# Two heads in the row halves of TensorE's array, with PSUM divided anew, in a transformer layer

### What is the reference?

```python
def attn(x):                                   # 16 heads of 16
    q, k, v = split(x @ W_exp + b_exp)         # each to heads of 16
    scores = q @ k.T * 16 ** -0.5              # causal: keys after the query get -1e10
    return (softmax(scores) @ v) @ W_comp + b_comp
def ffn(x):                                    # w_* are integers, times 1/127; hidden 768
    return (silu(x @ wg.T) * (x @ wu.T)) @ wd.T
x = x + attn(layernorm(x))
x = x + ffn(layernorm(x))
```

### What was edited?

Each head now has its own 48 rows of q and k: heads 0 and 2 of a unit at partition 0, heads 1 and 3 at partition 64, with the two rows for the maximum behind q, and no zero rows. A pair's two score matmuls have 48 or 50 rows each, one in either half of the array, and each goes into a PSUM bank of its own. The ring is two slots of two banks, and an event takes two heads; one VectorE reduction reads both banks, except in the masked diagonal blocks, which keep one instruction per head. The exponentials use three single banks in turn, one ScalarE instruction per head. The loads into SBUF are 12 instead of 9 per chunk and carry the same bytes, and the weight transposes at the start of `attend` use the three score banks.

```diff
-PAIR = 2 * HD
-ROWS = 3 * PAIR
+HALF = P // 2
+ROWS = 3 * HD
 ROWSM = ROWS + 2
+TERMS = ((0, 0), (0, 1), (1, 0))
 VW = 32
 JU = sum(CT * (c + 1) for c in range(QC))
 STEPS_BEFORE = [sum(CT * (a + 1) for a in range(c)) for c in range(QC + 1)]
 LEAD = 22
-QK_LOADS, V_LOADS = 9 * 16, 16
+QK_LOADS, V_LOADS = 12 * 16, 16
 PRING = 8
-RING = 3
+RING = 2
+SCORES = 3
 NEG = -1.0e30
-W_FIRST = 20
+W_FIRST = 10
...
-        self.q = sbuf(nc, ctx, f"q_sb{b}", [P, UH, S], F32R)
-        self.k = sbuf(nc, ctx, f"k_sb{b}", [P, PAIRS, S], F32R)
+        self.qk = sbuf(nc, ctx, f"qk_sb{b}", [P, 2, PAIRS, S], F32R)
...
+    def q(self, h, rows, toks):
+        at = HALF * (h % 2)
+        return self.qk[at:at + rows, 0, h // 2, toks]
...
+    def max_rows(self, h, toks):
+        at = HALF * (h % 2) + ROWS
+        return self.qk[at:at + 2, 0, h // 2, toks]
...
+        for r, term in enumerate(TERMS):
+            for x, part in enumerate(term):
+                rows = qk_scratch[part, bass.ds(x * D + g * (UH * HD), UH * HD), toks].rearrange(
+                    "(pair e r) t -> e r pair t", e=2, r=HD)
+                for e in range(2):
+                    row = HALF * e + HD * r
+                    sp.dma_start(self.qk[row:row + HD, x, :, here].bitcast(F32), rows[e]).then_inc(self.loaded[c], 16)
...
-                    pool.memset(unit0.q[0:ROWS, h].bitcast(F32), 0.0).then_inc(q_zero, 1)
+            inverse_deviation(0)
+            pool.memset(unit0.qk[:, 1].bitcast(F32), 1.0).then_inc(k_ones, 1)
...
-        events = []
+        groups = []
         for t in range(CT):
-            events += [("scores", c, t, (h,), x) for h in range(UH) for x in range(c)]
-
-            n = {0: UH, 1: 2 if c else 1}.get(t, 1)
-            events += [("scores", c, t, tuple(range(h, h + n)), c) for h in range(0, UH, n)]
-        at = [len(events) * i // (CT * (c + 1)) for i in range(CT * (c + 1) + 1)]
-        steps += [events[lo:hi] for lo, hi in zip(at, at[1:])]
+            groups += [[("scores", c, t, (h + e,), x) for e in range(2)] for x in range(c) for h in range(0, UH, 2)]
+            if c and t < 2:
+                groups.append([("scores", c, t, (e, e + 2), c) for e in range(2)])
+            else:
+                groups += [[("scores", c, t, (h + e,), c) for e in range(2)] for h in range(0, UH, 2)]
+        at = [len(groups) * i // (CT * (c + 1)) for i in range(CT * (c + 1) + 1)]
+        steps += [groups[lo:hi] for lo, hi in zip(at, at[1:])]
...
+        ring = [ctx.enter_context(nc.psum_tensor(f"ring{i}", [P, 2, CH], F32)) for i in range(RING)]
+        score_ps = banks(nc, ctx, "score_ps", SCORES)
...
+        def before_in_bank(n):
+
+            return n - SCORES if n >= SCORES else max(m for m in range(HU) if m % SCORES == n) - HU
...
-                    for pair in range(PAIRS):
-                        n = PAIRS * j + pair
-                        act.wait_ge(scores_full, s * (PAIRS * JU) + (n + 1))
-                        if pair == 0:
+                    for h in range(UH):
+                        n = UH * j + h
+                        act.wait_ge(scores_full, s * HU + (n + 1))
+                        if h == 0:
                             act.wait_ge(pv_done, s * JU + (j + 1))
-                        act.activation(probs[:, n % PRING, :, lo:CH], score_ps[pair][:, :, lo:CH], ACT.Exp,
+                        act.activation(probs[:, n // 2 % PRING, h % 2, lo:CH], score_ps[n % SCORES][:, lo:CH], ACT.Exp,
                                        scale=SCALE).then_inc(probs_done, 1)
...
+                        for e, (_, event) in enumerate(group):
+                            h = event[3][0]
+                            mm = dve.tensor_tensor_reduce(unread[:, k % RING, e, 0:n], slot[:, e, 0:n], consts.mask[:, CH - n:CH], 1.0, NEG,
+                                                          ALU.add, ALU.max, part_max[:, c % 2, h, t, x:x + 1])
+                        mm.then_inc(ring_free, 1)
+                    elif len(heads) == 1:
+                        dve.tensor_reduce(part_max[:, c % 2, heads[0] - 1:heads[0] + 1, t, x], slot[:], AX.X, ALU.max
+                                          ).then_inc(ring_free, 1)
                     else:
-                        dve.tensor_reduce(part_max[:, c % 2, heads[0]:heads[-1] + 1, t, x],
-                                          bank[:, 0:len(heads) * n].rearrange("p (h q) -> p h q", q=n), AX.X, ALU.max
+                        dve.tensor_reduce(part_max[:, c % 2, :, t, x].rearrange("p (h e) -> p e h", e=2),
+                                          slot[:, :, 0:len(heads) * n].rearrange("p e (h q) -> p e h q", q=n), AX.X, ALU.max
...
-                    for e, h in enumerate(heads):
-                        mm = pe.matmul(bank[:, e * n:(e + 1) * n], q[0:ROWS, h, q_at:q_at + P],
-                                       keys[0:ROWS, h // 2, x * CH:x * CH + n], start=(e == 0), stop=True,
-                                       skip_group_check=True)
+                    for e, (_, event) in enumerate(group):
+                        _, _, t, heads, x = event
+                        q_at = c * CH + t * P
+                        n = P * (t + 1) if x == c else CH
+                        for i, h in enumerate(heads):
+                            mm = pe.matmul(slot[:, e, i * n:(i + 1) * n], ops[b].q(h, ROWS, slice(q_at, q_at + P)),
+                                           ops[b].k(h, ROWS, slice(x * CH, x * CH + n)), start=(i == 0), stop=True,
+                                           skip_group_check=True)
                     if x == c and len(heads) > 1:
-                        last_keys = bank[:, 0:len(heads) * n].rearrange("p (h k) -> p h k", k=n)[:, :, n - P:n]
-                        mm = pe.matmul(last_keys, consts.ident_r[:], consts.mask_r[:, None, :].to_broadcast([P, len(heads), P]),
-                                       start=False, stop=True, skip_group_check=True)
+                        for e in range(2):
+                            last_keys = slot[:, e, 0:len(heads) * n].rearrange("p (h k) -> p h k", k=n)[:, :, n - P:n]
+                            mm = pe.matmul(last_keys, consts.ident_r[:], consts.mask_r[:, None, :].to_broadcast([P, len(heads), P]),
+                                           start=False, stop=True, skip_group_check=True)
...
-                n = PAIRS * (before[c] + jj) + pair
+                n = UH * (before[c] + jj) + 2 * pair
                 lo = P * max(0, jj - CT * c)
-                pe.wait_ge(probs_done, s * (PAIRS * JU) + (n - PAIRS + 1 + SC))
+                pe.wait_ge(probs_done, s * HU + (max(before_in_bank(n), before_in_bank(n + 1)) + 1 + SC))
                 for e in range(2):
-                    mm = pe.matmul(score_ps[pair][:, e, lo:CH], ops[b].k[0:ROWSM, pair, jj * P:(jj + 1) * P],
-                                   ops[b].q[0:ROWSM, 2 * pair + e, c * CH + lo:(c + 1) * CH], start=True, stop=True)
-                mm.then_inc(scores_full, 1)
+                    h = 2 * pair + e
+                    pe.matmul(score_ps[(n + e) % SCORES][:, lo:CH], ops[b].k(h, ROWSM, slice(jj * P, (jj + 1) * P)),
+                              ops[b].q(h, ROWSM, slice(c * CH + lo, (c + 1) * CH)), start=True, stop=True
+                              ).then_inc(scores_full, 1)
...
                     scores(s, b, c, jj, 1)
-                    fills(now[1:3])
+                    fills(now[1:2])
                     if len(pending) > LAG:
                         weigh(*pending.pop(0))
-                    fills(now[3:])
+                    fills(now[2:])
...
```

More of the change, by code:

```diff
@@ L96, in __init__, with k @@
         self.v_loaded = [ctx.enter_context(nc.semaphore(f"v_loaded{b}_{c}")) for c in range(QC)]
+    def q(self, h, rows, toks):
+        at = HALF * (h % 2)
+        return self.qk[at:at + rows, 0, h // 2, toks]
+    def k(self, h, rows, toks):
+        at = HALF * (h % 2)
+        return self.qk[at:at + rows, 1, h // 2, toks]
+    def max_rows(self, h, toks):
+        at = HALF * (h % 2) + ROWS
+        return self.qk[at:at + 2, 0, h // 2, toks]
     def load(self, sp, qk_scratch, v_scratch, g, c):
@@ L139, in project @@
         xT_lo = sbuf(nc, ctx, "xT_lo", [P, 2, KD, CH], F32R)
-        qk_now = [unit1.q[:, 2 * b:2 * b + 2, :].rearrange("p x (m t) -> p x m t", m=QKT) for b in range(2)]
+        qk_now = [unit1.qk[:, b].rearrange("p x (m t) -> p x m t", m=QKT) for b in range(2)]
         qk_hi, qk_lo = [[qk_now[b][:, part] for b in range(2)] for part in range(2)]
@@ L156, in project @@
         mask_zero, mask_made, rounded = sem("mask_zero"), sem("mask_made"), sem("rounded")
-        q_zero, k_ones, v_zero, v_ones = sem("q_zero0"), sem("k_ones0"), sem("v_zero0"), sem("v_ones0")
+        k_ones, v_zero, v_ones = sem("k_ones0"), sem("v_zero0"), sem("v_ones0")
         block = ctx.enter_context(nc.Block())
@@ L226, in _ @@
             pool.wait_ge(mask_made, 1)
-            for n in range(2):
-                inverse_deviation(n)
```

(97 more changed lines are left out.)

12 lines of the change are left out of this document (1 added, 11 removed).

### Where does the old version spend its time?

One profiled execution on the slowest core, in us unless ns is written; L12 is line 12 of the kernel. 1 busy time (PEld: TensorE's weight loads), 2 busy tenths in 40 slices (PEclk: granted clock), 3 DMA queues, 4 the chain that ended last, 5 costly groups with the idle time before them and its releaser, 6 DMA issues. The chain is left out here.

```text
span 1343.1 us, 24119 instructions
## 1 busy us (share of the span) xinstructions
PE 1266.8 (94%) x7352; PEld 805.0 (60%) x7352; DVE 981.9 (73%) x2036; ACT 694.3 (52%) x882; POOL 189.6 (14%) x327
## 2 busy tenths in 40 slices
PE   3996899999999999999999999999999969999998
PEld 2884555555555555555555555555554358888887
DVE  6875988788888877888887788888784045665553
ACT  2331456656656664665665566566657723333332
POOL 4101430010010001001000100100110021211100
PEclk9996899999999997999999799999999979999999
DMA  2799133024005103300410320040000121111100
GB/s 74 284 304 281 17 60 60 6 52 72 6 9 91 32 2 61 65 6 15 93 22 3 64 61 6 21 94 16 2 9 6 42 72 47 47 47 47 47 16 32
DMA packets 134254, 76.90 MB, mean 57 GB/s; under 512 B 89600, under 2 KB 113152, under 8 KB 134144
## 3 DMA queue, kind: packets, MB, share of 16 engines
q1 hardware_dynamic: 134144, 75.53, 22.1%
HBM read 45.62 MB, written 29.36 MB: 56 GB/s over the span
## 5 line engine op out<-in xcount | busy, mean ns | idle before, releaser
L610 ACT ACTIVATE probs<-score_ps 128x1024 f32<-128x1024 f32 (+3 forms) x640 | 543.2, 894 | 344.6 <-PE score_ps L718 343.0
L640 DVE TENSOR_REDUCE part_max<-ring 128x1 f32<-128x512 f32 (+2 forms) x848 | 550.0, 686 | 102.6 <-PE ring L696 63.6
L696 PE MATMUL ring<-k_sb,q_sb 96*128 96x512 f32 (+3 forms) x1280 | 444.2, 401 | 18.8 <-PEq L123 11.9
L718 PE MATMUL score_ps<-q_sb,k_sb 98*128 98x512 f32 (+3 forms) x1280 | 380.9, 381 | 5.8 <-issue 5.5
L696 PEld LDWEIGHTS ring<-k_sb,q_sb 96*128 96x128 f32 x1280 | 240.5, 195 | 186.7 <-DVE part_max L640 99.3
L738 PE MATMUL out_ps<-probs,v_sb 128*32 128x512 f32 (+3 forms) x2560 | 302.6, 546 | 1.1 <-POOL probs L569 1.1
L718 PEld LDWEIGHTS score_ps<-q_sb,k_sb 98*128 98x128 f32 x1280 | 227.9, 193 | 120.3 <-ACT probs L610 67.5
L569 POOL TENSOR_SCALAR_AFFINE_SELECT probs<-probs 128x256 f32<-128x256 f32 x256 | 103.4, 408 | 793.5 <-ACT probs L610 790.7
L636 DVE CUSTOM_DVE_ANT_0 unread<-ring,mask 128x384 bf16<-128x384 f32 (+2 forms) x288 | 164.2, 599 | 44.0 <-PE ring L696 40.7
L738 PEld LDWEIGHTS out_ps<-probs,v_sb 128*32 128x32 f32 x2560 | 50.8, 108 | 104.0 <-issue 72.6
L959 ACT ACTIVATE silu<-g_ps 128x512 f32<-128x512 f32 x48 | 28.6, 596 | 114.0 <-PE u_ps L1094 114.0
(11 more groups left out here) (105 smaller groups left out, 1212.0 us busy)
## 6 DMA issues: line engine op xcount, KB each, us to landing
qk_scratch<-q_sb SPq DMA_DIRECT2D x32, 512.0 KB, 5.2
q_sb<-qk_scratch SPq DMA_DIRECT2D x192, 64.0 KB, 2.7
k_sb<-qk_scratch SPq DMA_DIRECT2D x96, 128.0 KB, 2.9
xt<-in_L_attn_x SPq DMA_DIRECT2D x8, 512.0 KB, 3.7
v_scratch<-v_sb SPq DMA_DIRECT2D x8, 512.0 KB, 5.9
v_sb<-v_scratch SPq DMA_DIRECT2D x32, 128.0 KB, 3.4
ctx_scratch<-ctx_out SPq DMA_DIRECT2D x32, 128.0 KB, 2.0
ctx_now<-ctx_scratch SPq DMA_DIRECT2D x8, 512.0 KB, 3.9
```

Of the source, the lines that this page charges most:

```text
L610: act.activation(probs[:, n % PRING, :, lo:CH], score_ps[pair][:, :, lo:CH], ACT.Exp, scale=SCALE).then_inc(probs_done, 1)
L640: dve.tensor_reduce(part_max[:, c % 2, heads[0]:heads[-1] + 1, t, x], bank[:, 0:len(heads) * n].rearrange("p (h q) -> p h q", q=n), AX.X, ...
L696: mm = pe.matmul(bank[:, e * n:(e + 1) * n], q[0:ROWS, h, q_at:q_at + P], keys[0:ROWS, h // 2, x * CH:x * CH + n], start=(e == 0), stop=Tr ...
L718: mm = pe.matmul(score_ps[pair][:, e, lo:CH], ops[b].k[0:ROWSM, pair, jj * P:(jj + 1) * P], ops[b].q[0:ROWSM, 2 * pair + e, c * CH + lo:(c ...
```

### How long did it take before?

| | |
|---|---|
| Time, median of 3 runs | 1348.35 us (1347.86 to 1356.4) |
| Span of the profiled execution | 1343.1 us |
| Busy over the span | TensorE 1266.8 us (94%), VectorE 981.9 (73%), ScalarE 694.3 (52%), GpSimd 189.6 (14%) |
| Stretch 330 to 460 us, within `attend` | TensorE 129.80 us busy, VectorE 107.94, ScalarE 79.66, granted clock 1.00 |
| Last stretch, 980 to 1343 us | TensorE 336.50 us busy, VectorE 185.68, ScalarE 148.05, granted clock 0.97 |
| ScalarE's copies of `out_ps` that close the third and fourth chunk of one unit | start at 350.79 and 395.90 us |
| The first and last such copy of the kernel | 181.7 and 1069.4 us |

### Did it help?

The edit cost 2.7% of the run time.

| | before | after |
|---|---|---|
| Median | 1349.01 us (4 runs, 1347.86 to 1356.4) | 1400.17 us (4 runs, 1382.14 to 1437.41) |
| Ratio | | 1.0273 (95% interval 1.0201 to 1.0345) |
| Span of the profiled execution, mean granted clock | 1343.1 us, 0.970 | 1405.5 us, 0.878 |

The change makes the kernel slower. The four times after go with TensorE's mean granted clock: 1382.14 us at 0.902, 1393.13 at 0.890, 1407.21 at 0.878 (the profiled one) and 1437.41 at 0.850.

The account below looks back on a forecast made before the run. TensorE bounds the attention stage before (busy 129.8 of 130 us), the three-bank loop full steps after. Full and diagonal steps save about 6 us a unit, 48 us over eight, off 1348: 1300 us, 1245 to 1352 in 8 of 10.

Parts of the forecast that it names:

- the sum: Whole kernel: 24 x 0.05 + 16 x 0.3, about 6 us saved per unit; eight units 48 us, off 1348.
- The row halves run together: Attention steps: if both halves run together, score and ring matmuls cost half, about 0.85 us less TensorE work a step.
- ScalarE and VectorE: Each step: four exponentials of 0.55 us replace two of 0.97; two maxima of 0.686 become one of 1.2; neither fills it.
- The loop through three score banks: Full step: second score pair waits for first head's exponential; loop of 2.9 us, so most TensorE time saved becomes waiting.
- The diagonal steps: 16 steps of each unit: the loop's terms are shorter, some 2.35 us a step instead of 2.65.
- The last unit: No separate term: all eight units counted alike, with 40 steps and about 6 us saved in each.
- The clock: No term for it in the prediction; most of the TensorE time saved was said to turn into waiting.
- The way to the other side: Three banks and two ring slots starve ScalarE and VectorE; 0.1 us more a step, 1380 us; slower by over 1%: 0.12.

### Why was the prediction wrong?

The forecast was 1300 us (1245 to 1352), 48 us faster than before; measured were 1400.17 us, 51 us slower. The main cause of the measured outcome is TensorE's granted clock, which cost some 60 us: with the clock held up the kernel took 1335.78 us, and its steps at the full clock add up to about 1341, by the estimate below. The other 40 of the 100 us between forecast and result lie in the sum itself, which made the saving at the full clock too large.

That the clock is the main cause rests on three things.

- The four times of the changed kernel go with it: 1382.14 us at a mean clock of 0.902, up to 1437.41 at 0.850, against 1349.01 before with 0.970 in the profiled run. By an estimate from spans and mean clocks, the slowest run spends 160 us more at half speed than the fastest and is 55 us longer, 0.35 us for each. A step of 4.49 us at half clock instead of 2.94 loses the same share.
- In the profiled run (1405.5 us, before 1343.1), two stretches with half speed from about 745 to 860 us and 1073 to 1140 us hold 59.3 of the 62.4 us that it lost, and some 8 of these at most have another cause.
- With extra matmuls put into the places where TensorE waits, whose results only repeat others or are never read, it took 1335.78 us, 0.990 of the kernel before (0.9868 to 0.9931), at clocks of 0.946 to 0.954. This kernel computes more than the changed one, and its slowest run (1341.8 us) is 40 us below the changed kernel's fastest. The banks and waits are the same and a unit at the full clock takes as long (110.4 and 110.5 us), so what differs is the clock. The changed kernel was not run again beside it; the kernel before, which was, took 1347.34 us, as against 1349.01.

Step by step:

- **The row halves run together.** Right. The prediction had TensorE's score and ring matmuls cost half if they do. Two of 50 rows end after 0.50 us, where two of 98 rows took 0.74. Where the ring event is issued twice, its second pair adds 0.24 us (0.64 for two pairs, 0.40 for one), what one matmul cost before. With the row halves undone alone, a unit took 123.2 us instead of 110.4. The Trainium skill ("TensorE: Matmul & The Clock Gate", section "Measured speedup vs the span model") gives 3.07 times for four row tiles. The trace agrees in kind: two halves run in the issue time of one matmul; four tiles stand in no run here.
- **ScalarE and VectorE.** Right in size: 596 ns for a 512-column exponential, 1224 ns for a maximum over 1024 columns, estimated as 0.6 and 1.2 us.
- **The loop through three score banks.** Right. With three banks the second score pair of a step waits for the first head's exponential. This loop was forecast as 2.9 us for a full step and measured as 2.94: 1.67 us (forecast 1.57) from the second pair to the next first pair, 0.62 (0.63) to ScalarE, 0.65 (0.7) for the exponential and the semaphore, of which the exponential itself is 0.60. So TensorE's saving turned into waits, as said: 0.52 us a step for the first exponential.
- **The diagonal steps.** Mis-sized. These 16 of a unit's 40 steps were to fall from 2.65 to 2.35 us; a unit at the full clock takes 110.5 us instead of 112.9, which with 24 full steps of 2.9 leaves about 2.55 for each of the 16. The saving is 2.4 us a unit, not 6.
- **The last unit.** Missed. It has few ring events, so its steps before were shorter than the loop through the banks: 2.21 us on the mean of two full steps (1044.83 to 1049.25 between weighings), where the loop now takes 2.61 (1049.69 to 1052.30 between first pairs, with the clock held up). With the clock nearly full the unit takes 90.7 us, against 81.5 before. With 2.4 us from each of the other seven, about 8 us are left of the 48 forecast, by this estimate; the kernel with the extra matmuls was 1.0% faster than before, some 13 us.
- **The clock.** This is the step that failed first of all. The sum took all its durations from rows at clock 1.00 and called the TensorE time saved "waiting", as if waiting were free. The profile before had the warning: behind each end of the program's loop over two units, where TensorE is idle for nearly 3 us at issue (2.84 at the later one), the clock fell to half, and it was full again within 20 us while TensorE had no idle time. After the change, behind a gap of 2.67 us at the later end, TensorE was busy 93% of the time and the clock stayed at half for about 115 us; a step took 4.49 us instead of 2.94. Behind the earlier end, with a gap of 3.03 us and TensorE busy 92% of the time, it was back after 12 us, so the long stay is not the rule. It fell also without such a gap, at 286 us, where no wait was longer than about half a microsecond.
- **The way to the other side.** Named with a wrong mechanism: three banks and two ring slots were to starve ScalarE and VectorE in turn, at 0.1 us a step. At the full clock a unit is not longer (110.5 us, 112.9 before), save the last. That its 1380 us lie next to the fastest run, 1382.14, is luck.

What each part does: PSUM divided anew, without the row halves, took 1425.07 us in one run at a clock of 0.977, and a unit at the full clock 123.2 us instead of 112.9. The row halves without the new division took 1333.38 us, 0.9869 of before (0.9784 to 0.9954), although at a clock of 0.904, and a unit at nearly the full clock 106.1 us. So the division of PSUM is what costs at the full clock, and the row halves are what pays, in part given back by the clock.

What stays open is what exactly the clock answers to. With the row halves alone it fell in most units; ahead of one such fall TensorE was busy 19.54 of 20 us, with no wait over 0.33 us. Nor is it known why one fall of the changed kernel lasted 12 us and another 115. Filling the waits with the same matmuls of 48 rows held it up, so these matmuls alone don't keep it down; whether they count for less than full-row ones was not tried.

### What carries over to other kernels?

Where an engine's clock falls when it has less to do, as TensorE's did here, time taken off it isn't free when something else sets the pace: look, in the profile before, at how long the clock stays down behind each gap, and price the steps at half clock too. A quick test for the cause is to add harmless matmuls where TensorE waits; if the kernel gets faster while its steps at the full clock stay as long as they were, it was the clock. And when two parts come in one change, time them apart: here one of them was worth about 1.3% (0.5 to 2.2) and the other cost over 5%, in one run.

### What did the runs show of the hardware that was not expected?

- The clock fell to half at 286 us behind 14 us of steps in which TensorE never waited longer than 0.53 us at a time; with the row halves alone it fell behind 20 us without a wait over 0.33 us. The Trainium skill ("TensorE: Matmul & The Clock Gate", section "What's actually happening") has two states, set by how busy the engine has been, and puts the fall behind an idle stretch. The two levels agree with the trace (0.50 and 1.00 in the windows); on the fall the trace differs from that section.
- At half clock, 93% busy did not bring the full clock back for about 115 us behind one end of the loop, while behind the other, at 92% busy, it was back after 12 us. With the ring matmuls issued twice it was back within 20 us behind both.
- Two matmuls in the two row halves cost the issue time of one (0.24 us a pair of 512 columns), each with a PSUM bank of its own.
